# Splitting the next head's key and value weights ahead of the softmax, and GpSimd's weight remainders one batch later in the mixer's last output phase

## What was changed

In the attention, ScalarE makes the high parts of the next head's key and value weights in the middle of the head's fifth step, right after the eviction of the projected keys and values, and no longer at the end of that step; GpSimd's place for the remainders stays. In the mixer's last output phase GpSimd makes the remainder of weight b-2 in batch b, where it made that of b-1, and the remainder of the first context batch moves behind the loop, ahead of the last norm's power.

```diff
--- before.py
+++ after.py
@@ -95,6 +95,7 @@
 
 K_ITEM, V_ITEM, O_ITEM, NI = 4, 5, 6, 10
 FIRST_ITEMS, ITEMS = (4, 5, 0, 1, 2, 3, 6, 7, 8, 9), (0, 1, 2, 6, 3, 7, 8, 9, 4, 5)
+ITEMS_KV = (8, 9)
 EARLY = 6
 
 
@@ -102,8 +103,14 @@
 
     kh, b = n // NB + 1, n % NB
     if kh == HK:
-        return ()
-    return [NI * kh + x for x in ((0, 1), (2, 3), (4, 5), (6, 7), (8, 9), (), (), ())[b]]
+        return []
+    return [NI * kh + x for x in ((0, 1), (2, 3), (4, 5), (6, 7), (), (), (), ())[b]]
+
+
+def keys_in(n):
+
+    kh, b = n // NB + 1, n % NB
+    return [NI * kh + x for x in ITEMS_KV] if b == 4 and kh < HK else []
 
 
 class Attention:
@@ -1376,10 +1383,8 @@
                     for b in range(1, NB + 1):
                         if b < NB:
                             gated_lo(g, b, (0,))
-                            if last_group and b <= EARLY:
-                                e.w_lo(pool, b - 1)
-                            elif last_group:
-                                e.ctx_lo(pool, 0)
+                            if last_group and 2 <= b:
+                                e.w_lo(pool, b - 2)
                             gated_lo(g, b, (1,))
                         rstd(g, b - 1)
                         if not last_group and b in (2, 3):
@@ -1394,6 +1399,7 @@
                 with pool.Fori(0, GM - 1) as g:
                     group(g)
                 group(GM - 1, True)
+                e.ctx_lo(pool, 0)
                 norm_rstd(c, pool, s, NB - 1)
                 e.ctx_lo(pool, 1)
 
@@ -1807,6 +1813,8 @@
                     o_hi(n)
                     q_hi(n + 2)
                     evac_kv(n + 3)
+                    for m in keys_in(n):
+                        e.w_hi(act, m)
                     probs_hi(n + 1)
                     exp(n + 2)
                     k_hi(n + 3)
@@ -1852,7 +1860,7 @@
                 e.ctx_lo(pool, 4)
                 for n in range(U - 3):
                     k_power(n + 3)
-                    for m in weights_in(n):
+                    for m in keys_in(n) + weights_in(n):
                         e.w_lo(pool, m)
                     q_power(n + 3)
                     if n + 5 < NB:
```

## What the kernel has to compute

```python
# mixer: per batch, out = gated @ out_proj_w.T, gated from the scan and the gate
# cross attention, keys and values from the context and the latents:
q = rms_norm(x @ Wq)              # 32 heads of 128
k, v = rms_norm(kv @ Wk), kv @ Wv  # 8 key and value heads of 128
o = softmax(q @ k.T / sqrt(128)) @ v
x = layernorm(x + o @ Wo)
```

## The kernel as it stood

| what | value |
|---|---|
| time, median of 3 runs | 2675.28 us (2673.12 to 2677.63) |
| profiled execution | 2670.47 us, its span 2668.7 us |
| TensorE (PE) busy over the span | 2508.4 us, 94% |
| VectorE, ScalarE, GpSimd busy | 1866.1, 1121.5, 1059.2 us |
| mixer's last output phase and norm, 1641 to 1717 us | PE 59.80 of 76 us busy, GpSimd 40.75, clock 0.86 |
| attention, 1717 to 2605 us | PE 842.66 of 888 us busy, ScalarE 484.43, clock 0.98 |

### One profiled run, no edit

The page is one execution under the profiler, slowest core; times in us unless marked ns, Lnnn a source line. Parts: engine busy times, 40 slices in busy tenths (PEclk is TensorE's granted clock), DMA queues, the critical chain, the costliest instruction groups (busy, mean ns, idle before and its releaser), DMA issues. The chain is left out here.

```text
span 2668.7 us, 39228 instructions
## 1 busy us (share of the span) xinstructions
PE 2508.4 (94%) x14088; PEld 2054.7 (77%) x14088; DVE 1866.1 (70%) x2540; ACT 1121.5 (42%) x2649; POOL 1059.2 (40%) x877
## 2 busy tenths in 40 slices
PE   7877699999999999999999998799999999999968
PEld 4445488888888888888888886688888888888856
DVE  4865597795886968869778595466666666666653
ACT  2321334333343343434434333355555655655531
POOL 3101265555555655556555554442322322222100
PEclk9988799999999999999999999899999999999989
DMA  4000241230421303314123141010100101100010
GB/s 151 1 0 9 103 150 48 87 115 28 142 87 60 138 32 115 115 41 149 40 90 113 47 144 60 20 37 17 41 17 25 33 18 32 33 17 17 1 55 32
DMA packets 61555, 163.83 MB, mean 61 GB/s; under 512 B 8336, under 2 KB 8976, under 8 KB 52944
## 3 DMA queue, kind: packets, MB, share of 16 engines
q1 hardware_dynamic: 59232, 158.14, 17.4%
q10 hardware_dynamic: 2160, 3.43, 0.4%
HBM read 158.92 MB, written 2.62 MB: 61 GB/s over the span
## 5 line engine op out<-in xcount | busy, mean ns | idle before, releaser
L260 PE MATMUL pair<-XH,d_w_hi 128*128 128x512 f32 x1160 | 474.8, 409 | 28.3 <-POOL d_w_lo L1325 10.5
L261 PE MATMUL pair<-XL,d_w_hi 128*128 128x512 f32 x1160 | 462.4, 399 | 0.0
L262 PE MATMUL pair<-XH,d_w_lo 128*128 128x512 f32 x1160 | 461.8, 398 | 0.0
L1443 DVE TENSOR_TENSOR_SCAN d_decay<-d_decay,m_delta 128x1024 f32<-128x1024 f32 x128 | 359.6, 2810 | 13.0 <-DMA d_decay<-token_decays 11.5
L1344 POOL TENSOR_TENSOR d_decay<-d_decay,d_cb 128x1024 f32<-128x1024 f32 x128 | 309.2, 2416 | 135.3 <-DVE d_decay L1443 125.5
L1325 POOL TENSOR_TENSOR d_w_lo<-d_w,d_w_hi 128x512 fp32r<-128x512 f32 x144 | 186.9, 1301 | 283.7 <-ACT d_w_hi L1207 283.0
L260 PEld LDWEIGHTS pair<-XH,d_w_hi 128*128 128x128 f32 x1160 | 220.4, 190 | 86.7 <-issue 19.9
L1428 DVE SCALAR_TENSOR_TENSOR d_hs<-pair,d_conv,d_hs 128x1016 f32<-128x1016 f32 (+2 forms) x192 | 242.9, 1265 | 31.9 <-ACT d_hs L1232 27.4
L262 PEld LDWEIGHTS pair<-XH,d_w_lo 128*128 128x128 f32 x1160 | 220.2, 190 | 53.3
L261 PEld LDWEIGHTS pair<-XL,d_w_hi 128*128 128x128 f32 x1160 | 220.7, 190 | 47.3
L1349 POOL TENSOR_TENSOR d_gated_lo<-d_gated,d_gated_hi 128x512 fp32r<-128x512 f32 x128 | 173.3, 1356 | 154.6 <-ACT d_gated_hi L1251 154.6
(11 more groups left out here) (276 smaller groups left out, 6072.8 us busy)
## 6 DMA issues: line engine op xcount, KB each, us to landing
d_decay<-token_decays SPq DMA_DIRECT2D x64, 1024.0 KB, 4.9
d_w<-in_L_w_groups SPq DMA_DIRECT2D x144, 256.0 KB, 2.7
e_w<-in_L_w_heads SPq DMA_DIRECT2D x80, 256.0 KB, 2.7
d_wo<-in_L_wo_groups SPq DMA_DIRECT2D x64, 256.0 KB, 5.0
X<-in_x SPq DMA_DIRECT2D x8, 256.0 KB, 10.3
b_ctx<-in_ctx SPq DMA_DIRECT2D x8, 256.0 KB, 11.9
e_ctx<-in_ctx_t SPq DMA_DIRECT2D x4, 512.0 KB, 6.9
out<-X SPq DMA_DIRECT2D x8, 256.0 KB, 2.0
```

The lines of the kernel that those rows point to most:

```text
L260: pe.matmul(out, wh, xh, start=first, stop=False)
L261: pe.matmul(out, wh, xl, start=False, stop=False)
L262: return pe.matmul(out, wl, xh, start=False, stop=last)
L1443: v.tensor_tensor_scan(r, r, m["DELTA"][:], 0.0, ALU.mult, ALU.add).then_inc(q["decay"], 1)
```

## A guess before measuring

The prediction took TensorE to bound the kernel where the change acts: 11.0 + 12.2 - 0.3 - 0.5 = 22.4 us off 2675.3, so 2653 us, 8 times in 10 between 2646 and 2661.

## Timing with the edit

The edit saved 1.4% of the run time.

The changed kernel took 2639.28 us in the median of four runs (2635.3 to 2641.93), the kernel before 2675.45 us (2673.12 to 2677.63): 0.9864 of the time, with a 95% interval of 0.9846 to 0.9881. That is 36 us less.

A forecast was written before the change was run, and what follows sets the result against it.

The forecast's parts named there:

- Which waits go, and that nothing takes their place: Mixer's last group: six `d_gated_lo` waits, 11.0 us, go; attention's seven later heads: nearly all 12.2 us of `e_wkv_lo` waits go.
- The clock: TensorE's clock, 0.86 granted in the mixer's output phase, may move the time by a few us either way.
- The size of the waits: TensorE stands 1.81 us in a mixer batch and 1.75 us at a head; reckoned 11.0 and 12.2 us in all.
- The costs: Mixer's tail: context remainder before the last norm's power, 0.3 us; attention: copies delaying the probabilities' split and softmax, 0.5 us.

## Afterwards

### Why the prediction was wrong, and which part held

**Which waits go, and that nothing takes their place: right.** The prediction said that six of the seven waits for the gated remainder in the mixer's last output phase (11.0 us) and the seven for the next head's key and value remainders (12.2 us) would go. They went entirely, and from that phase on no other wait of TensorE grew by more than 0.3 us. Each part of the change alone gave its share: 18.4 us with the mixer's part alone and 16.7 us with the attention's alone, 35.1 us together, of 36 us.

**The clock: the step that failed.** The prediction said that TensorE's clock "may move by a few us either way" and gave it no term in the sum. In the kernel before, TensorE ran 3.4 us at half clock, 1.2 in place of 2.4 GHz, behind three of the mixer's waits and two of the attention's, 8.5 us lost by the estimate of half their length; the profile shows those five stretches at a granted clock of 0.50 or 0.51. When the kernel before was given seven unused matmuls ahead of each of the thirteen waits, so that its operands came as late as ever but TensorE hardly stood, all five stretches went and the kernel took 2664.6 us in place of 2672.3. The trace had this before the forecast: it showed the stretch of the phase and the norm, 76 us, at a clock of 0.86, with these three stretches half of its 20.7 us at half clock, and matmuls of 0.63 us among others of 0.40 us, right behind the waits. The forecast left the clock's direction open and did not charge these stretches to the waits.

The Trainium skill, "TensorE: Matmul & The Clock Gate", section "HAM oscillation — how this bites in real kernels", describes the like for a kernel that waits some 3 to 5 us for transfers between its groups of matmuls: the clock goes down, and the next group starts at half rate. The trace here agrees in kind, but its waits were shorter, 1.6 to 1.9 us by the matmul rows, and only five of thirteen were followed by half clock. The section reckons the cost as the throttled time times (1 - 1.2/2.4); by that, an estimate, 17.0 us at half clock cost 8.5 us, and the run with the waits filled measured 7.6 us.

**The size of the waits: too small by 3 to 4 us.** The prediction took the idle time from the matmul rows, 1.75 us a head. In the kernel before, the step from one eviction of the projected keys to the next took 14.82 us across the first head's end (1808.75 to 1823.57); in the changed kernel the same step took 12.81 us (1788.97 to 1801.78), 2.01 us less. The record of a matmul lasts 0.40 us where the next starts 0.23 us after it, so the idle time counted from the record's end is too short. The rows of TensorE's weight loads, in the kernel before, have the fuller figure:

```profile
PEld pair L260 <- POOL e_wkv_lo L176: 13.9, 7, 2.0
PEld pair L260 <- POOL d_gated_lo L1349: 13.2, 6, 2.3
```

That is 13.9 us where 12.2 us was reckoned. In the mixer one of the first batches at full clock shrank from 7.82 to 5.73 us, by 2.09 us, which makes 12.5 us for six; the row above has 13.2 us. The forecast reckoned 11.0 us.

**The costs: right in kind, small in fact.** The copies moved ahead of the softmax made it 0.49 us later; 0.33 us of slack was left at the first head's end, and TensorE's waits for the key remainder stayed at 4.8 us, so the 0.5 us set aside for it was not paid. The context remainder ahead of the last norm lengthened the time from the start of the mixer's last power for the gated norm to the start of the layer norm's last power from 3.10 to 3.31 us, 0.2 us where 0.3 us was reckoned.

**The sum, once more.** Mixer: 12.5 to 13.2 us of waits and three half-clock stretches at an estimated 1.7 us, less 0.2 us, make 17.4 to 18.1 us; the mixer's last output phase shrank by 17.3 us. Attention: 13.9 us and two stretches of 1.7 us make 17.3 us; the rest of the span shrank by 15.4 us against the kernel before, but by 17.1 us (956.6 to 939.5) against the kernel with the mixer's part alone. The changed kernel and the one with the mixer's part alone both had 23.9 us at half clock behind the attention's end, and the kernel before 20.5 us. TensorE was busy for 7.0, 6.9 and 3.8 us of these stretches, and 3.2 us more of busy time at half clock are worth 1.6 us. Why that stretch differs stays open.

The main cause of the measured outcome: TensorE was the engine that bounded the kernel (busy for 94% of the span), and 13 idle times of some 2 us went from its path, about 26 us; the half-clock running that those idle times had brought about went with them, about 8 us more. That is some 34 of the 36 us.

### What to carry to other kernels

When a wait of TensorE is to go, look at the granted clock behind it, in windows of a few us: stretches at half clock that begin right behind the wait can be part of its price, here a third on top. Whether they are, a run shows that fills the wait with unused matmuls and leaves everything else as late as it was. Read the length of a wait from the weight loads or from the step between two equal instructions, since the matmul records overlap and hid some 0.2 us of each wait here. And let a helper engine that serves the bounding one never stand in program order on something that isn't due yet: one place later in GpSimd's list, at no cost in work, was worth 18 us.

### What was not expected of the hardware

Idle times of TensorE as short as 1.8 to 2.3 us, between long busy stretches, were followed by 3.4 us at half clock, but not each of them: behind two of the seven equal waits at the heads' ends, and behind three of the six in the mixer. It was the same two and the same three when everything ran some 3 to 20 us earlier. What picks them was not settled. And unused matmuls in the idle time, 91 of them, made the kernel 7.6 us faster though no result was computed from them.
